# Degrees in two parts, three output buffers, and products of zeros in the build of a graph kernel

## The chip, the cores and the metric

The kernel runs on one core of one Trainium2 chip. A core has engines that run their own instruction streams and wait for each other by semaphores: PE (TensorE: products of matrices, preceded by loads of weights, PEld), DVE (VectorE), ACT (ScalarE), POOL (GpSimd) and SP (SyncE, which here only issues transfers). The metric is the time of one execution on the device in microseconds (us).

## The reference, cut to what matters

There are 3125 nodes with 128 features and 100000 edges, the targets sorted. Ten stages follow one another: a graph convolution (GCN), two SAGE layers, four GRU steps, two more GCN layers, with normalised rows between blocks. All of them use the same sum over edges. The part that the change touches is the scaling by degrees:

```
deg  = segment_sum(ones, dst + self loops)        # 1 + number of edges into a node
dinv = deg ** -0.5
out  = dinv[d] * sum over edges (dinv[s] * (x @ W)[s]) + b     # GCN; SAGE divides by max(deg, 1)
x    = layernorm(x + block(x))                                 # the last of these is the output
```

## The kernel before, in words

**The build.** The kernel first counts the edges into a dense matrix of 3125 by 3125 fp16 numbers that stays in SBUF (`counts`, seen as `AT`), and then each of the nine stages that follow is a dense product with it. The targets are cut into windows of five nodes (W), eight windows make a quad of windows (QW), and there are 79 quads (NQ; the last has one window). A slot is one product on PE of up to 125 edges: two one-hot matrices, made by DVE, give the counts of the window in PSUM. Eight slots are a row of slots (SB), four rows a turn (32 slots), four turns a group; 34 turns are run, 32 of them in a loop of eight groups and two in a short loop behind it.

- PE, `add_up` (L967 to L995): at the head of a turn it loads the words of that turn's address table from SBUF into registers (L978), and eight more ahead of the fourth row (L983). Each row waits for its one-hot matrices (`hot_ready`) and for cleared PSUM (`zeroed`), then runs eight products (L994), each of which counts `slots_done`. Once in a group PE also makes the table of the next group (L932 to L939, `tables`) and turns its keys (L949 and L950, `turn_keys`).
- DVE, `hot` (L639 to L646): one instruction (L644) makes the one-hot matrices of a row; there are four buffers, one for each row of a turn, so DVE may start on a row when PE has done that row of the turn before (`slots_done`). Between them stand the small steps of the next group (L575 to L606).
- ACT, `keep` and `clear` (L1162, L1168): a quad whose slots are done is copied from PSUM into `counts`, then its PSUM is cleared; there are three such buffers (RING). Row 125 of the PSUM tile holds the column sums, the degrees, because the one-hot matrices carry a column of ones.

**Between the build and the first stage.** When all 79 quads are kept (`win_kept`), SP brings the degrees, one row of `counts`, into 25 partitions (`DEGR`, L329), PE turns them into 25 columns (L1014), DVE and ACT make `dinv` and `s1` (L716 to L720, the root on ACT at L1190). Ahead of that, DVE works out power-of-two scales from bounds (L673 to L688, which wait for a root on ACT at L1187 that stands behind the last `keep` in ACT's order) and adds self loops to the diagonal (`loops`, L703, seven blocks). Stage 0 (`prep`) then makes, block by block (seven blocks of four or three chunks of 125 nodes), `x * dinv` (L766), the fp16 upper part of it (L740) and the remainder (L741), all on DVE. PE's first stage starts with the first block (`parts_done`), at L1036 (`spmm`); each block of columns is 25 chunks, two products for each (upper part and remainder).

**The last stage (`gcn2`).** PE makes the aggregate of block b (L1036), ACT copies it (L1212), PE multiplies by the weights (`dense`, L1067), DVE scales (L802), normalises (L730 to L735) and SP stores the block (L383). Ahead of each block, DVE's `rest` (L841, L842) fills the block's output buffer with the residual. There are two buffers (`U2`), so `rest` of block b waits until block b-2 is stored. In DVE's order `rest` of block b+1 stands ahead of the scaling of block b, and `dense` of block b waits for the scaling of block b-1 (`dense_free`).

Of the kernel before, what the change touches and what calls it, by code (L numbers as in the profile page):

```python
# [24 lines left out]
W = 5  # L25
# [26 lines left out]
def chunks_of(b):  # L52
    return BLOCKS[b]

def build(nc, x_d, dst_d, edges_d, w0_d, b0_d, a_d, w1lt_d, b1_d, w1rt_d, w2lt_d, b2_d, w2rt_d,
# [8 lines left out]
    with ExitStack() as ctx:  # L65
# [32 lines left out]
        RX = at(O_XS, CPB * D, F32, P).rearrange("p (c f) -> p c f", f=D)  # L98
        U2 = [at(o, CPB * D, F32, P).rearrange("p (c f) -> p c f", f=D) for o in (O_U, O_PA + 12800)]
        XALL = at(O_PB, NC * D, F32, P).rearrange("p (c f) -> p c f", f=D)  # L100
        WA = at(O_W, D)
# [13 lines left out]
        small = {}  # L115
        for name, cnt in (("dinv", NC), ("s1", NC), ("sd", NC), ("mv", 2 * CPB), ("rs", CPB), ("ab", 1),
                          ("gb", 6), ("st", 6 * CPB), ("sq", 3), ("mx", 3), ("sc", 3), ("si", 3), ("bd", 3), ("bc", 2)):
            small[name] = at(o, cnt)
            o += cnt * 4
        dinv, s1, sd = (small[k][0:P] for k in ("dinv", "s1", "sd"))  # L120
        mv = small["mv"][0:P].rearrange("p (c t) -> p c t", t=2)
# [6 lines left out]
        EPSC = at(o + 256, 1, F32, P)  # L128
        DEGR = at(0, N, F16, NC)

# [75 lines left out]
        names = (  # L206
            "edges_in pairs_in chunk_step chunks_ready nokey_ready ekey_ready ekey_stored wpack_in vectors_in x_in deg_in wc_kept rows_kept "

# [8 lines left out]
            "cmp_done tables_mm tables_read idx_ready gather_asked gather_in keys_made wk_ready ck_ready kr_mm kr_kept "  # L217
            "hot_ready slots_done zeroed build_dve win_kept "

            "deg_mm deg_plus deg_root "  # L220

# [3 lines left out]
            "sd_ready var_ready r_ready z_ready pre_n n_ready nx_ready nx_copied x2_stored0 x2_stored1 "  # L225
            "out_stored0 out_stored1 "
        ).split()
# [21 lines left out]
        for s, (kind, pin, pout) in enumerate(STAGES):  # L249
# [3 lines left out]
            for b in range(NB):  # L253
# [8 lines left out]
                if kind in ("gcn0", "sage1", "sage2", "gcn1", "gcn2"):  # L262
                    own += ["dense_free", "u_ready"]
                if kind in ("prep", "gru_last"):
                    own += ["u_ready"]
# [20 lines left out]
                if kind == "gcn2":  # L286
                    event(f"out_stored{b % 2}", k, 16)

# [13 lines left out]
        def _(sp):  # L302
# [31 lines left out]
            for s, (kind, pin, pout) in enumerate(STAGES):  # L334
# [28 lines left out]
                for b in range(NB):  # L363
# [20 lines left out]
            for i in ("out_stored0", "out_stored1"):  # L384
                sp.wait_ge(S[i], total[i])
# [58 lines left out]
        def _(dve):  # L444
# [222 lines left out]
            dve.memset(PRE, 0.0).then_inc(S["build_dve"], 1)  # L667

# [46 lines left out]
            deg = ps[7][0:P, 0:NC]  # L715
            dve.tensor_scalar(sd, deg, 1.0, None, ALU.add).then_inc(S["deg_plus"], 1)  # L716
            step(dve.tensor_scalar(s1, deg, 1.0, None, ALU.max))
            dve.reciprocal(s1, s1)
            dve.wait_ge(S["deg_root"], 1)
            step(dve.reciprocal(dinv, sd))  # L720

# [22 lines left out]
            def elem(s, b):  # L744
# [3 lines left out]
                cs = slice(c0, c0 + m)  # L748
                u, t = U2[b % 2][:, 0:m, :], T[:, 0:m, :]
                d0 = ps[2][0:P, 0:m * D].rearrange("p (c f) -> p c f", f=D)  # L750
# [5 lines left out]

                if kind in ("prep", "gcn0", "sage1", "sage2", "gcn1"):
# [6 lines left out]
                if kind == "prep":  # L764
                    wait("x_in", 16)
                    each(m, lambda j: dve.tensor_scalar(u[:, j, :], XALL[:, c0 + j, :], own(dinv, j), None, ALU.mult),  # L766
                         "u_ready")
                    split2(u, cs, pout, sc[0:P, 0:1])
                    return
                wait("stage_w", val("stage_w", s))  # L770
# [63 lines left out]
            def rest(s, b):  # L834

                m, c0 = chunks_of(b), START[b]
                cs = slice(c0, c0 + m)
                u, t = U2[b % 2][:, 0:m, :], T[:, 0:m, :]
                if b >= 2:
                    wait(f"out_stored{b % 2}", val(f"out_stored{b % 2}", s, b - 2))  # L840
                step(dve.tensor_tensor(t, PB[0][:, cs, :], PB[1][:, cs, :], ALU.add))  # L841
                each(m, lambda j: dve.scalar_tensor_tensor(u[:, j, :], t[:, j, :], sd[:, c0 + j:c0 + j + 1], BB,  # L842
                                                           ALU.mult, ALU.add))

            for s in range(NS):
                if STAGES[s][0] == "prep":
                    for b in range(NB):
                        elem(s, b)
                    continue
# [16 lines left out]
        def _(pe):  # L866
# [105 lines left out]
            def add_up(turn, turned=None):  # L972
# [6 lines left out]
                for r in range(RB):  # L979
# [155 lines left out]
        def _(act):  # L1135
# [165 lines left out]
```

## Time and profile before

| | us |
|---|---|
| median of three runs (1079.17 to 1080.14) | 1079.39 |
| the profiled execution | 1079.51 |
| its span, first to last instruction | 1077.7 |
| PE busy | 940.5 |
| DVE busy | 551.4 |
| ACT busy | 304.3 |

Times in the rows are microseconds from the span's start. In a row of a timeline stand the start, the time, engine and line, operation, shapes, the number of instructions merged in the row (x), and in brackets the idle time before it and what ended it.
### The profile page before, as it was taken

Reading aid. Unit: us, or ns where it says so; the run is one execution under the profiler, and the core shown is the slowest. Engines: PE = TensorE matmul, PEld = TensorE weight load, DVE = VectorE, ACT = ScalarE, POOL = GpSimd, SP = SyncE. Lnnn points to the kernel's source line nnn. Section 1 sums busy time; section 2 is a strip of 40 time slices with the busy share of each in tenths; the row PEclk is TensorE's granted clock in tenths of the full one; section 3 lists DMA queues with packets and bytes.
Section 4 is the critical chain, followed back from the end, with each engine's and each line's share of the span. In section 5 each row is a group of like instructions: output and inputs, shape, how many; then the busy total and the mean of one; then the engine's idle time right before and its main releaser. Section 6 shows DMA issues by size and latency. Waiting matters only on the chain.

```text
span 1077.7 us, 14988 instructions
## 1 busy us (share of the span) xinstructions
PE 940.5 (87%) x5424; PEld 566.0 (53%) x5425; DVE 551.4 (51%) x1325; ACT 304.3 (28%) x415; POOL 22.5 (2%) x38
## 2 busy tenths in 40 slices
PE   5466665554899999999999999999999999899995
PEld 4356555443456556556545544554565455456453
DVE  8599998675557432256333332331333357544454
ACT  2114779996011111111022211211221234200000
POOL 2001000000000000000000000000000000000000
PEclk9665775555899999999999999999999999999998
DMA  5200000000000000001100000000000000000001
GB/s 134 73 6 5 10 5 5 5 5 6 15 20 25 16 1 1 8 20 27 29 1 1 1 16 1 1 1 15 1 1 21 14 15 20 12 1 1 17 20 31
DMA packets 21143, 16.26 MB, mean 15 GB/s; under 512 B 1400, under 2 KB 20277, under 8 KB 21093
## 3 DMA queue, kind: packets, MB, share of 16 engines
q1 hardware_dynamic: 20340, 14.09, 4.7%
q0 software_dynamic: 752, 1.47, 0.5%
q8 instruction: 35, 0.57, 0.2%
q14 instruction: 16, 0.12, 0.0%
HBM read 10.61 MB, written 4.79 MB: 14 GB/s over the span
## 4 chain that ended last, share of the span: by engine, by line
PE 77%; DVE 10%; issue 4%; ACT 4%; DMA 3%; POOL 0%; ACTq 0%; DVEq 0%; SPq 0%
PE windows L1036 52%; PE windows L994 7%; DVE arena L644 5%; PE windows L1059 4%; PE windows L1060 4%; PE windows L1067 2%; ACT counts L1162 2%; PE windows L1062 2%; PE windows L1061 2%; ACT windows L1168 1%; DMA out<-arena 1%; PE bank L1085 1%; PE windows L1070 1%; PE bank L1095 1%; DMA arena<-counts 1%
## 5 line engine op out<-in xcount | busy, mean ns | idle before, releaser
L1036 PE MATMUL windows<-counts,arena 125*128 125x500 f16 (+1 forms) x3150 | 610.7, 353 | 5.6 <-DVE arena L741 5.6
L1036 PEld LDWEIGHTS windows<-counts,arena 125*128 125x128 f16 x3150 | 305.8, 97 | 287.6 <-issue 8.4
L994 PE MATMUL windows<-arena 125*128 125x125 f16 x1088 | 116.7, 288 | 85.5 <-DVE arena L644 50.4
L644 DVE TENSOR_TENSOR arena<-arena 125x2000 f16<-125x2000 f16 x136 | 155.5, 1198 | 21.8 <-PE windows L994 19.3
L994 PEld LDWEIGHTS windows<-arena 125*128 125x128 f16 x1088 | 99.6, 132 | 101.6 <-DVE arena L644 83.8
L1162 ACT ACTIVATE counts<-windows 126x1000 f32 (+1 forms) x78 | 79.1, 1014 | 62.0 <-PE windows L994 62.0
L740 DVE TENSOR_SCALAR arena<-bank 125x512 f16<-125x512 f32 (+1 forms) x21 | 13.3, 634 | 156.1 <-PE bank L1085 156.1
L1212 ACT ACTIVATE arena<-windows 128x500 f32<-128x500 f32 (+1 forms) x42 | 22.6, 537 | 209.3 <-PE windows L1062 129.3
L1168 ACT ACTIVATE windows<-arena 128x1000 f32<-128x1000 f32 x76 | 76.5, 1007 | 2.4
L784 DVE TENSOR_TENSOR arena<-windows,arena 125x512 f32<-125x512 f32 (+1 forms) x14 | 8.9, 634 | 86.8 <-PE windows L1070 86.8
L1059 PE MATMUL windows<-arena 128*128 128x500 f32 (+1 forms) x112 | 51.4, 540 | 1.7 <-DVE arena L811 1.6
L1060 PE MATMUL windows<-arena 128*128 128x500 f32 (+1 forms) x112 | 51.1, 537 | 0.0
L774 DVE SCALAR_TENSOR_TENSOR arena<-windows,arena 125x128 f32<-125x128 f32 x50 | 14.3, 344 | 61.3 <-PE windows L1067 61.3
L809 DVE SCALAR_TENSOR_TENSOR arena<-windows,arena 128x500 f32<-128x500 f32 (+1 forms) x28 | 19.1, 681 | 49.3 <-ACT arena L1233 48.7
L1212 ACT ACTIVATE arena<-windows,arena 128x500 f32<-128x500 f32 (+1 forms) x21 | 13.2, 627 | 109.2 <-PE windows L1067 57.9
L1067 PE MATMUL windows<-arena 128*125 128x128 f32 x250 | 39.9, 277 | 4.3 <-DVE arena L802 3.4
L1242 ACT ACTIVATE arena<-arena 125x4 f32<-125x4 f32 (+1 forms) x28 | 8.3, 297 | 117.0 <-DVE arena L731 117.0
L1067 PEld LDWEIGHTS windows<-arena 128*125 128x125 f32 x250 | 35.5, 191 | 8.8 <-issue 4.2
L1236 ACT ACTIVATE arena<-arena 128x500 f32<-128x500 f32 (+1 forms) x28 | 18.7, 667 | 57.0 <-DVE arena L811 57.0
L1060 PEld LDWEIGHTS windows<-arena 128*128 128x128 f32 x112 | 21.2, 189 | 20.8 <-issue 14.7
L1207 ACT ACTIVATE arena<-arena 128x500 f32<-128x500 f32 (+1 forms) x14 | 8.0, 574 | 82.8 <-PE windows L1070 82.8
L1059 PEld LDWEIGHTS windows<-arena 128*128 128x128 f32 x112 | 20.7, 190 | 15.9 <-issue 10.2
(252 smaller groups left out, 709.2 us busy)
## 6 DMA issues: line engine op xcount, KB each, us to landing
arena<-in_x SPq DMA_DIRECT2D x1, 1562.5 KB
arena<-in_x SPq DMA_DIRECT2D x4, 250.0 KB
x<-arena SPq DMA_DIRECT2D x4, 250.0 KB
arena<-x SPq DMA_DIRECT2D x4, 250.0 KB
out<-arena SPq DMA_DIRECT2D x4, 250.0 KB
counts<-in_edges SPq DMA_DIRECT2D x1, 781.2 KB
edge_keys<-counts SPq DMA_DIRECT2D x1, 781.2 KB
gate_weights<-counts SPq DMA_DIRECT2D x1, 768.0 KB, 8.0
```

The lines of the kernel that those rows point to most:

```text
L644: dve.tensor_tensor(LM[:, r, :, 0:P, :], IO2.rearrange("p (a n) k -> p a n k", a=1).broadcast_to([P, SB, P, 2]), key.rearrange("p (j a k) ...
L809: step(dve.scalar_tensor_tensor(r, ps[5][:, 0:q], gb[:, 5:6], r, ALU.add, ALU.mult))
L994: pe.matmul(to[i], LM[:, r, i // 2, :, i % 2], LM[:, r, SB // 2 + i // 2, 0:WC, i % 2], start=False, stop=False, skip_group_check=True).th ...
L1036: i = pe.matmul(agg, part[:, k, :], AT[:, k, o_:o_ + m], start=k == 0 and q == 0, stop=k == NC - 1 and q == len(pin) - 1)
L1059: pe.matmul(ps[2 + g][:, 0:m], WCG[:, g * D:(g + 1) * D], AG[:, 0:m], start=True, stop=False)
L1060: pe.matmul(ps[2 + g][:, 0:m], WHH[:, g * D:(g + 1) * D], xt, start=False, stop=True)
L1061: pe.matmul(ps[4][:, 0:m], WCG[:, 2 * D:3 * D], AG[:, 0:m], start=True, stop=True)
L1062: i = pe.matmul(ps[5][:, 0:m], WHH[:, 2 * D:3 * D], xt, start=True, stop=True)
L1067: i = pe.matmul(ps[2][0:P, j * D:(j + 1) * D], AG[:, j * P:(j + 1) * P], WA, start=True, stop=True)
L1162: act.activation(ATX[:, :, bass.ds(q * (QW * W), QW * W)].rearrange("p c (m d) -> p c m d", d=W), eight(half)[0:P + 1].rearrange("p m (d c ...
L1168: act.activation(eight(half), ZR.rearrange("p (a b) -> p a b", a=1).broadcast_to([128, QW, WC]), ACT.Copy).then_inc(S["zeroed"], 1)
L1212: act.activation(AG[:, 0:m], agg, ACT.Copy, scale=scale).then_inc(S["ag_ready"], 1)
```

## The change

1. In `add_up`, ahead of the eighth product of the third row 6, and of the fourth row 16, products of zeros (125 columns each, added to the place of the eighth product).
2. The degrees go in two parts: chunks 0 to 21 (FORE, six blocks) as soon as 69 quads are kept, chunks 22 to 24 after the last. The loops of the first six blocks go with the first part. The root of the bounds moves to the head of ACT's stream.
3. Stage 0 is shared: ACT makes the upper part in one step (`upper`, x times `dsc`, which is `dinv` times the scale), DVE the remainder in one step (`lower`).
4. The last stage has a third output buffer (`RX`, free by then).

```diff
-        DEGR = at(0, N, F16, NC)
+        FORE = START[NB - 1]
+        DEGR = [at(O_AG, FORE * P, F16, NC), at(28000, (NC - FORE) * P, F16, NC)]
+        U3 = [*U2, RX]
...  SP
-            sp.wait_ge(S["win_kept"], NQ)
-            sp.wait_ge(S["build_dve"], 1)
-            sp.dma_start(DEGR, counts[P:P + 1, 0:NC * N]).then_inc(S["deg_in"], 16)
+            sp.wait_ge(S["win_kept"], -(-FORE * P // (QW * W)))
+            sp.dma_start(DEGR[0], ATX[P:P + 1, :, 0:FORE * P]).then_inc(S["deg_in0"], 16)
+            sp.wait_ge(S["win_kept"], NQ)
+            sp.dma_start(DEGR[1], ATX[P:P + 1, :, FORE * P:N]).then_inc(S["deg_in1"], 16)
+            sp.wait_ge(S["deg_mm"], 2)
...
-                        sp.dma_start(ov[:, cs, :], U2[b % 2][:, 0:n, :]).then_inc(S[f"out_stored{b % 2}"], 16)
+                        sp.dma_start(ov[:, cs, :], U3[b % 3][:, 0:n, :]).then_inc(S[f"out_stored{b % 3}"], 16)
...  DVE
-            dve.wait_ge(S["win_kept"], NQ)
-            for b in range(NB):
-                loops(1, b)
-            dve.wait_ge(S["deg_mm"], 1)
-            ...
+            dve.wait_ge(S["win_kept"], -(-FORE * P // (QW * W)))
+            for b in range(NB - 1):
+                loops(1, b)
+            def degrees(h):
+                cs = (slice(0, FORE), slice(FORE, NC))[h]
+                dve.wait_ge(S["deg_mm"], h + 1)
+                deg = ps[7 - h][0:P, cs]
+                dve.tensor_scalar(sd[:, cs], deg, 1.0, None, ALU.add).then_inc(S["deg_plus"], 1)
+                step(dve.tensor_scalar(s1[:, cs], deg, 1.0, None, ALU.max))
+                dve.reciprocal(s1[:, cs], s1[:, cs])
+                dve.wait_ge(S["deg_root"], h + 1)
+                step(dve.reciprocal(dinv[:, cs], sd[:, cs]))
+                step(dve.tensor_scalar(dsc[:, cs], dinv[:, cs], sc[0:P, 0:1], None, ALU.mult), "dsc_ready")
+            def lower(b):
+                wait("upper_done", b + 1)
+                for c in range(START[b], START[b] + chunks_of(b)):
+                    i = dve.scalar_tensor_tensor(PA[1][:, c, :], XALL[:, c, :], dsc[:, c:c + 1], PA[0][:, c, :],
+                                                 ALU.mult, ALU.subtract)
+                i.then_inc(S["parts_done"], 1)
+            degrees(0)
+            dve.wait_ge(S["x_in"], 16)
+            for b in range(NB - 1):
+                lower(b)
+            degrees(1)
+            dve.wait_ge(S["win_kept"], NQ)
+            loops(1, NB - 1)
+            lower(NB - 1)
...  rest(s, b)
-                if b >= 2:
-                    wait(f"out_stored{b % 2}", val(f"out_stored{b % 2}", s, b - 2))
+                if b >= 3:
+                    wait(f"out_stored{b % 3}", val(f"out_stored{b % 3}", s, b - 3))
...  PE, add_up, row r
                     for i in range(SB):
+                        if i == SB - 1:
+                            for _ in range({RB - 2: 6, RB - 1: 16}.get(r, 0)):
+                                pe.matmul(to[i], ZZ, ZZ[:, 0:WC], start=False, stop=False, skip_group_check=True)
...  PE, behind the build
-            pe.wait_ge(S["deg_in"], 16)
-            for c in range(NC):
-                i = pe.matmul(ps[7][0:P, c:c + 1], DEGR[:, c * P:(c + 1) * P], ones[0:NC, 0:1], start=True, stop=True)
-            i.then_inc(S["deg_mm"], 1)
+            for h, (f, l) in enumerate(((0, FORE), (FORE, NC))):
+                pe.wait_ge(S[f"deg_in{h}"], 16)
+                for c in range(f, l):
+                    i = pe.matmul(ps[7 - h][0:P, c:c + 1], DEGR[h][:, (c - f) * P:(c - f + 1) * P], ones[0:NC, 0:1],
+                                  start=True, stop=True)
+                i.then_inc(S["deg_mm"], 1)
...  ACT
+            def upper(blocks):
+                for b in blocks:
+                    for c in range(START[b], START[b] + chunks_of(b)):
+                        i = act.activation(PA[0][:, c, :], XALL[:, c, :], ACT.Copy, scale=dsc[:, c:c + 1])
+                    i.then_inc(S["upper_done"], 1)
+            act.wait_ge(S["sums_done"], 1)
+            act.activation(sq, sq, ACT.Sqrt).then_inc(S["bounds_root"], 1)
             with act.Fori(0, NQ // RING - 1) as three:
...
-            act.wait_ge(S["sums_done"], 1)
-            act.activation(sq, sq, ACT.Sqrt).then_inc(S["bounds_root"], 1)
-            act.wait_ge(S["deg_plus"], 1)
-            act.activation(sd, sd, ACT.Sqrt).then_inc(S["deg_root"], 1)
+            for h, cs in enumerate((slice(0, FORE), slice(FORE, NC))):
+                if h:
+                    upper(range(NB - 1))
+                act.wait_ge(S["deg_plus"], h + 1)
+                act.activation(sd[:, cs], sd[:, cs], ACT.Sqrt).then_inc(S["deg_root"], 1)
+                act.wait_ge(S["dsc_ready"], h + 1)
+            upper((NB - 1,))
```

## Rows read from the trace of the kernel before

**Rows 1.** Stretches: length, busy PE, PEld, DVE, ACT, POOL, then PEclk, DMA share, GB/s.
```profile
54.00:172.00 118.00, 76.95 (x801) 69.39 (x798) 112.80 (x166) 67.42 (x68) 10.83 (x6) 0.65 0.03 7
172.00:262.20 90.20, 49.01 (x420) 40.38 (x420) 58.19 (x75) 85.03 (x88) 1.89 (x2) 0.52 0.01 3
```

**Rows 2.** DVE's waits from 54 to 172: total us, times, longest.
```profile
DVE arena L606 <- PE bank L950: 2.0, 3, 0.8
DVE arena L644 <- PE windows L994: 1.8, 5, 0.4
```

**Rows 3.** Timeline of the build: a group's step on DVE, products at either clock.
```profile
108.69 3.51 PE L994 MATMUL windows<-arena 125*128 125x125 f16 x32 [1.31 <-DVE arena L644]
...
133.81 0.28 DVE L601 TENSOR_SCALAR arena<-arena 128x125 f32<-128x125 f32 x1
...
150.72 1.56 PE L994 MATMUL windows<-arena 125*128 125x125 f16 x24 [1.34 <-DVE arena L644]
...
154.64 0.28 DVE L601 TENSOR_SCALAR arena<-arena 128x125 f32<-128x125 f32 x1
```

**Rows 4.** Four shorter stretches of the build, columns as in rows 1.
```profile
47.00:50.60 3.60, 3.17 (x8) 1.40 (x8) 0.53 (x3) 0.00 (x0) 0.80 (x2) 0.50 0.00 0
50.70:54.00 3.30, 0.37 (x7) 0.38 (x8) 1.63 (x2) 0.00 (x0) 0.00 (x0) 1.00 0.00 0
109.00:112.00 3.00, 3.00 (x31) 2.93 (x29) 3.00 (x3) 1.94 (x2) 0.00 (x0) 0.50 0.16 43
112.20:118.90 6.70, 2.47 (x35) 2.15 (x34) 6.36 (x8) 5.85 (x6) 0.00 (x0) 1.00 0.00 0
```

**Rows 5.** The chain of waits over the end of the build: start, us, what.
```profile
255.28 1.01 PE windows L994 x8
...
258.60 3.53 PE windows L994 x32
...
262.62 7.60 DMA arena<-counts
...
270.26 2.83 PE bank L1014 x25
...
276.28 22.93 PE windows L1036 x100
```

**Rows 6.** Timeline, DVE and ACT behind the build, and a small transfer of the last stage.
```profile
264.09 0.15 DVE L673 COPY arena<-arena 128x1 f32<-128x1 f32 x1 [6.46 <-ACT arena L1187]
266.82 2.15 DVE L703 TENSOR_TENSOR counts<-counts,arena 125x500 f16<-125x500 f16 x7
273.95 0.87 DVE L766 TENSOR_SCALAR arena<-arena 125x128 f32<-125x128 f32 x4
1005.90 0.29 DVE L852 TENSOR_TENSOR arena<-arena 128x128 f32<-128x128 f32 x1 [4.25 <-DMA arena<-gate_rows]
```

**Rows 7.** Groups by line and shape: busy us, mean ns, idle before.
```profile
L1236 ACT ACTIVATE arena<-arena 128x500 f32<-128x500 f32 x16 | 11.4, 712 | 27.1 <-DVE arena L811 27.1
L1236 ACT ACTIVATE arena<-arena 128x375 f32<-128x375 f32 x12 | 7.3, 607 | 29.8 <-DVE arena L811 29.8
```

**Rows 8.** Timeline of the last stage.
```profile
1007.17 1.14 DVE L842 SCALAR_TENSOR_TENSOR arena<-arena 125x128 f32<-125x128 f32 x4
1059.37 0.89 PE L1067 MATMUL windows<-arena 128*125 128x128 f32 x6
1060.10 4.32 PE L1036 MATMUL windows<-counts,arena 125*128 125x375 f16 x26
1064.50 0.57 ACT L1212 ACTIVATE arena<-windows,arena 128x375 f32<-128x375 f32 x1 [3.99 <-PE windows L1036]
1065.14 0.56 DVE L841 TENSOR_TENSOR arena<-arena 125x384 f32<-125x384 f16 x1 [3.46 <-DMA out<-arena]
1067.77 1.54 PE L1067 MATMUL windows<-arena 128*125 128x128 f32 x6 [3.36 <-DVE arena L802]
1070.12 0.87 DVE L802 SCALAR_TENSOR_TENSOR arena<-windows,arena 125x128 f32<-125x128 f32 x3
```

More of the change, by code:

```diff
@@ L115, in build @@
         small = {}
-        for name, cnt in (("dinv", NC), ("s1", NC), ("sd", NC), ("mv", 2 * CPB), ("rs", CPB), ("ab", 1),
+        for name, cnt in (("dinv", NC), ("s1", NC), ("sd", NC), ("dsc", NC), ("mv", 2 * CPB), ("rs", CPB), ("ab", 1),
                           ("gb", 6), ("st", 6 * CPB), ("sq", 3), ("mx", 3), ("sc", 3), ("si", 3), ("bd", 3), ("bc", 2)):
@@ L119, in build @@
             o += cnt * 4
-        dinv, s1, sd = (small[k][0:P] for k in ("dinv", "s1", "sd"))
+        dinv, s1, sd, dsc = (small[k][0:P] for k in ("dinv", "s1", "sd", "dsc"))
         mv = small["mv"][0:P].rearrange("p (c t) -> p c t", t=2)
@@ L206, in build @@
         names = (
-            "edges_in pairs_in chunk_step chunks_ready nokey_ready ekey_ready ekey_stored wpack_in vectors_in x_in deg_in wc_kept rows_kept "
+            "edges_in pairs_in chunk_step chunks_ready nokey_ready ekey_ready ekey_stored wpack_in vectors_in x_in deg_in0 deg_in1 wc_kept rows_kept "
             "consts library iota_ready col_mm wc_mm wc_done rows_mm gate_pre gate_done rows_done setup_read "
@@ L217, in build @@
             "cmp_done tables_mm tables_read idx_ready gather_asked gather_in keys_made wk_ready ck_ready kr_mm kr_kept "
-            "hot_ready slots_done zeroed build_dve win_kept "
-            "deg_mm deg_plus deg_root "
+            "hot_ready slots_done zeroed win_kept "
+            "deg_mm deg_plus deg_root dsc_ready upper_done "
             "loops_set gated stage_w rx_in rx_free parts_done agg_done ag_ready dense_done dense_free xs_ready xt_ready u_ready "
@@ L225, in build @@
             "sd_ready var_ready r_ready z_ready pre_n n_ready nx_ready nx_copied x2_stored0 x2_stored1 "
-            "out_stored0 out_stored1 "
+            "out_stored0 out_stored1 out_stored2 "
         ).split()
@@ L263, in build @@
                     own += ["dense_free", "u_ready"]
-                if kind in ("prep", "gru_last"):
+                if kind == "gru_last":
                     own += ["u_ready"]
@@ L286, in build @@
                 if kind == "gcn2":
-                    event(f"out_stored{b % 2}", k, 16)
+                    event(f"out_stored{b % 3}", k, 16)
         def val(name, s, b=None):
@@ L382, in _ @@
                         sp.wait_ge(S["u_ready"], val("u_ready", s, b))
-                        sp.dma_start(ov[:, cs, :], U2[b % 2][:, 0:n, :]).then_inc(S[f"out_stored{b % 2}"], 16)
-            for i in ("out_stored0", "out_stored1"):
+                        sp.dma_start(ov[:, cs, :], U3[b % 3][:, 0:n, :]).then_inc(S[f"out_stored{b % 3}"], 16)
+            for i in ("out_stored0", "out_stored1", "out_stored2"):
                 sp.wait_ge(S[i], total[i])
@@ L666, in _ @@
                 hot(groups * GB + i)
-            dve.memset(PRE, 0.0).then_inc(S["build_dve"], 1)
             dve.wait_ge(S["max_done"], 1)
@@ L710, in _ @@
             step(dve.memset(EPSC, EPS))
-            dve.wait_ge(S["win_kept"], NQ)
-            for b in range(NB):
-                loops(1, b)
-            dve.wait_ge(S["deg_mm"], 1)
[L715 to L720, printed above, removed]
+            dve.wait_ge(S["win_kept"], -(-FORE * P // (QW * W)))
[22 more added lines that the diff above has]
+            degrees(1)
+            dve.wait_ge(S["win_kept"], NQ)
+            loops(1, NB - 1)
+            lower(NB - 1)
+            made["parts_done"] = NB
             def each(m, fn, name=None):
@@ L748, in elem @@
                 cs = slice(c0, c0 + m)
-                u, t = U2[b % 2][:, 0:m, :], T[:, 0:m, :]
+                u, t = (U3[b % 3] if kind == "gcn2" else U2[b % 2])[:, 0:m, :], T[:, 0:m, :]
                 d0 = ps[2][0:P, 0:m * D].rearrange("p (c f) -> p c f", f=D)
@@ L755, in own @@
                     return v[:, c0 + j:c0 + j + 1]
-                if kind in ("prep", "gcn0", "sage1", "sage2", "gcn1"):
+                if kind in ("gcn0", "sage1", "sage2", "gcn1"):
                     if b >= 2:
@@ L763, in elem @@
                         wait("tf_done", before("tf_done", s, 0))
[L764 to L769, printed above, removed]
                 wait("stage_w", val("stage_w", s))
@@ L837, in rest @@
                 cs = slice(c0, c0 + m)
-                u, t = U2[b % 2][:, 0:m, :], T[:, 0:m, :]
-                if b >= 2:
-                    wait(f"out_stored{b % 2}", val(f"out_stored{b % 2}", s, b - 2))
+                u, t = U3[b % 3][:, 0:m, :], T[:, 0:m, :]
+                if b >= 3:
+                    wait(f"out_stored{b % 3}", val(f"out_stored{b % 3}", s, b - 3))
                 step(dve.tensor_tensor(t, PB[0][:, cs, :], PB[1][:, cs, :], ALU.add))
@@ L846, in _ @@
                 if STAGES[s][0] == "prep":
-                    for b in range(NB):
-                        elem(s, b)
                     continue
```

## The prediction, made before the change was run

> **What bounds the kernel now.** I read the busy table by stretches first, then the waits of DVE in the build, the timeline there, the chain of waits over the end of the build, and the timeline of the last stage. In the build two engines take turns at being the bound: up to about 172 us DVE is busy 112.8 of 118 us, from there to 262.2 ACT is busy 85.0 of 90.2 us; PE is busy 65% and 54% of these stretches, at a clock that is mostly the half one (0.65 and 0.52) [rows 1]. Then 14.15 us pass between the end of the last product of the build (258.60 + 3.53 = 262.13) and the first product of stage 1 (276.28), and the chain shows what fills them: ACT's last copy, 7.60 us of a transfer of the degrees, 25 small products, and 3.2 us of DVE [rows 5]. From there PE runs almost without a pause until 1064.42 (1060.10 + 4.32). The end hangs on DVE: ahead of the last blocks it waits some 4 us for a store (3.46 in the row shown), then works off two blocks one behind the other, while PE stands 3.36 us [rows 8].
>
> **Part 1, products of zeros.** 22 more products in each of 34 turns. A product costs 3.51 / 32 = 0.110 us at the half clock and 1.56 / 24 = 0.065 us at the full one [rows 3], so a turn of PE goes from 3.5 to 5.9 us at the half clock and from 2.1 to 3.5 us at the full one; the table and the keys of the next group come on top once in four turns. DVE's pace is (154.64 - 133.81) / 4 = 5.2 us a turn [rows 3]. So the cost depends on the clock. Do products of zeros count for it? Before the loop PE clears PSUM with six products of zeros (L963): busy 3.17 of 3.6 us at 0.50, with two short transposes behind, and the clock stood at 1.00 in the 3.3 us after that [rows 4]. I take it that they do. What holds it: after PE was busy 3.00 of 3.00 us at 0.50, the clock was 1.00 for 6.7 us, in which PE was busy 2.47, and half again after that [rows 4]. With the zeros PE would have 3.5 of 5.2 us filled at the full clock, 67% against 37% there, and at the half clock it would never be idle, which is the state ahead of each rise. So I expect the full clock in most of the stretch that DVE paces.
>
> What that gives: DVE's waits there for the turned keys, 2.0 us, go; its waits for PE behind L644, 1.8 us, I leave, since most of them are equal pauses of 0.3 to 0.4 us that a quicker PE need not shorten [rows 2]. Value -2.0, between -3.8 and 0. In the stretch that ACT paces, a window near the end fits one slot, so a turn's 32 slots are four quads of 1.9 us, 8 us; PE needs at most 5.9 of it, so ACT hides all of it. The price there: the eighth product of the fourth row is done 16 x 0.110 = 1.8 us later at most. ACT waits for the slots of a quad, but three buffers let PE be two quads, 4 us, ahead; cost 0, and if that cover is gone see the rivals. DVE waits for that product only with the fourth matrix of the next turn.
>
> The last turn has no cover: its 32 products run 3.53 us in one piece and ACT's last copy waits for all of them [rows 5]. With 54 it is 5.9 us (+2.4) at the half clock, 3.5 (0) at the full one. PE comes from the sparse stretch, with 16 zeros just before; I take the middle, +1.2.
>
> **Part 2 and 3, from the build to stage 1.** The first transfer starts when 69 quads are kept; ACT takes 85.0 / 88 = 0.97 us an instruction and two for a quad [rows 1], so ten quads before the end at 262 is near 243 us, and 7.60 us of transfer end near 250: hidden by the build. DVE's bounds, which waited until 264.09 for ACT's root [rows 6], can start when DVE has made its last matrices. That is near 258, or at most 1.8 us later, since the last matrix waits for the fourth row of the turn before; bounds, small steps and six of the seven loops take (268.97 - 264.09) - 0.3 = 4.6 us, ending by 264.4. Now the chain, counted from the end of the last product:
> - 22 of the 25 products: 22 x 2.83 / 25 = 2.5 us at the half clock, by the ratio of the products 1.5 at the full one [rows 5]; I take 2.2.
> - plus one, root, reciprocal: from 273.09 to 273.95, 0.86 us [rows 5, 6]; one more step of about 0.2 for dsc. 1.05.
> - ACT's upper part of four chunks. The trace has no such copy. An activation from SBUF with a scalar per partition takes 712 ns for 500 columns and 607 for 375, 0.84 ns a column, so 607 - 247 x 0.84 = 400 ns for 128; four make 1.6 us. Ends: the columns alone (0.11 each, 0.4) and the row of 375 (0.61 each, 2.4) [rows 7]. I take 1.6.
> - DVE's remainder of four chunks, priced by L842, 1.14 us [rows 8], and 0.15 for the waits between engines. 1.3.
>
> Together 6.1 us instead of 14.15: -8.0. Behind the waits: PE must also do the last three chunks' products before stage 1, and these wait for a second transfer, issued when the last quad is kept (262.6). It is an eighth of the first; its cost lies between nothing and 7.60. The nearest row, a transfer for which DVE stood 4.25 us [rows 6], puts its end at 266.9, before 268.2 where stage 1 would begin; at 7.60 stage 1 would start 2.4 us later. SP waits for these products with all loads of stage 1 behind it; they are used 20 us later. On DVE the second degrees, one loop and the last block queue behind six blocks; PE needs that block last.
>
> Once stage 1 runs, PE takes 22.93 / 100 x 2 = 0.46 us a chunk [rows 5]; ACT at 0.40 and DVE at 0.29 a chunk, side by side, keep ahead. The first products run at the half clock in both kernels; I leave the difference at 0, within 1 us.
>
> A rule against this sharing: the Trainium skill, "ScalarE: Activation LUTs", section "Rules for kernel authors", says to give products to VectorE rather than ScalarE. The trace gives VectorE 0.22 us for a product of 128 columns (0.87 for four) [rows 6] and 0.29 for the remainder [rows 8], 0.51 a chunk and above PE's 0.46; shared, the slower half is 0.40. By the trace the sharing is right; by the rule it would be the third rival. The same page's "What ACT_TABLE_LOAD costs" gives figures from which I estimate 0.29 us for the copy; with it the sum would be 0.4 us lower.
>
> **Part 4, the third buffer.** The residual of a block then waits for the store of three blocks back, done long before, so DVE is ready when PE is. The end is PE's: 1064.42, ACT's copy to 1065.07, a pause of 0.25 as between L802's end and L1067 there, six products 0.89 [rows 8] at the full clock, DVE's scaling at about 1066.2 instead of 1070.12. What follows stays as it is: -3.9. Ends: -3.2 if these products run in 1.54 us as now, -4.2 without the pause.
>
> **Sum.** -2.0 + 1.2 - 8.0 - 3.9 = -12.7. Against the profiled execution, 1079.51 us (its span is 1077.7, 1.8 lie around it, and the median of the runs shown is 0.12 lower), 1066.8. Terms at their ends, not all at once, give 1062 to 1072.
>
> **The rivals.**
> - *Slower: PE becomes the bound of the build.* If the zeros don't hold the clock, a turn takes 5.9 us instead of 5.2 for the 118 / 5.2 = 23 turns that DVE paces: +16, no -2.0, the last turn +2.4, the rest as forecast: about 1086. It decides from 5.6 us a turn (23 x 0.42 eats the 9.5 that the other parts leave). For it: the clock of the build is low now. Against it: rows 4.
> - *ACT is held back.* If half of the 1.8 us by which the fourth row is later reaches ACT in each of the 90.2 / 8 = 11 turns that it paces, +10: 1077. For: ACT has no idle time to lose there. Against: the buffers.
> - *ACT paces stage 1's start* (the rule above): at 0.61 us a chunk, the first block is 0.8 later and 22 chunks outlast PE's 0.46 by 3.3: 1071. For: the copy is not in the trace; against: its columns alone cost a quarter of that.
> - *The zeros change nothing before the last turn* (the keys wait for something else): 1069, inside the forecast's range.
>
> **How the numbers follow.** Forecast with the fourth rival 0.77, PE the bound 0.08, ACT held back 0.08, ACT pacing 0.07. Within 0.2% (2.2 us) counts as no change, about what a measurement of this kernel can tell. Faster: 0.77 + 0.07 + 0.06 of the ACT-held case = 0.90; same 0.02; slower 0.08. The range 1061.5 to 1073 holds the forecast and the ACT-paced case.
>
> **What would show it.** PEclk over 54 to 172 near 0.9 and no wait of DVE on the transposes: part 1 right; near 0.65 with DVE below 90% busy: the first rival. ACT idle by microseconds between copies after 172: the second. From the last product with counts to the first of stage 1 about 6 us, with the second transfer landed before it. No wait for a store at L841, and DVE's last scaling within 2 us of PE's last aggregate. A build that ends more than 4 us later than now, measured at its last product, would make the prediction wrong.

## The result, and the profile after

The change made the kernel slower: 1087.22 us (median of four runs, 1085.86 to 1088.56) against 1079.77 for the kernel before beside it, a ratio of 1.0066 [1.0048, 1.0084]. The forecast was 1066.8. The profiled execution took 1085.86 us with a span of 1084.0, 6.3 more than the span before, and that splits into four parts. The build's last product ends 18.4 us later (280.50 against 262.13); from there to the first product of stage 1 pass 5.17 us instead of 14.15 (-9.0); stage 1 to the last aggregate is 0.25 longer; and from there to the end it is 3.3 shorter. Everything behind the build came out close to the forecast. The build, which was to be a little shorter, ate it all.

The two stretches of [rows 1] in the kernel after (length, busy PE, PEld, DVE, ACT, POOL, then PEclk, DMA share, GB/s):

```profile
54.00:172.00 118.00, 80.21 (x1165) 74.63 (x1162) 103.02 (x147) 58.34 (x58) 5.92 (x5) 0.91 0.02 6
172.00:262.20 90.20, 61.01 (x661) 54.79 (x661) 59.65 (x85) 80.72 (x82) 2.83 (x3) 0.70 0.02 5
```

The clock rose, from 0.65 to 0.91 in the first stretch, as forecast, and from 0.52 to 0.70 in the second. Yet less work got done in the same time: DVE 147 instructions instead of 166, ACT 58 instead of 68. Neither is as busy as it was, so something else now sets the pace. DVE's waits in the first stretch (total us, times, longest), against 2.0 and 1.8 us in [rows 2]:

```profile
DVE arena L649 <- PE windows L1017: 8.6, 14, 1.1
DVE arena L611 <- PE bank L969: 5.8, 5, 1.3
```

DVE waits for PE, and PE is only 68% busy. What PE does with the rest is in its own timeline (start, us, line, operation, number merged, and in brackets the idle time before with what ended it):

```profile
86.93 0.57 PE L1017 MATMUL windows<-arena 125*128 125x125 f16 x7 [0.28 <-DVE arena L649]
87.34 1.05 PE L1016 MATMUL windows<-arena 128*128 128x125 f16 x16
88.23 0.22 PE L1017 MATMUL windows<-arena 125*128 125x125 f16 x1
90.02 1.47 PE L1017 MATMUL windows<-arena 125*128 125x125 f16 x23 [1.57 <-DVE arena L649]
91.33 0.49 PE L1016 MATMUL windows<-arena 128*128 128x125 f16 x6
91.67 0.22 PE L1017 MATMUL windows<-arena 125*128 125x125 f16 x1
92.19 0.57 PE L1017 MATMUL windows<-arena 125*128 125x125 f16 x7 [0.30 <-DVE arena L649]
```

The pause of 1.57 us at the head of a turn is still there, no shorter than the 1.31 and 1.34 of [rows 3]. The zeros were meant to lie under it; they lie in front of it. The bracket names DVE, but by the trace's records DVE's matrix for that row had been ready for 3.2 us; in groups two to five each matrix had been ready for 1.48 to 4.18 us when PE used it, and for 0.06 to 2.26 in the kernel before. What PE does in that pause no view lists, since loads of registers are not counted as busy; the records of PE's instruction stream have them. The load of the 28 words takes 1.87 us, the one of eight words 0.59. From the start of the first to the turn's first product pass 2.37 to 2.54 us in every turn but the very first, in all kernels that load 28 words there. In the turn shown the load starts at 87.62, when six of the sixteen zeros have started, and ends at 89.50; work on addresses follows, and the first product starts at 90.02.

Behind the build, the chain of waits (start, us, what), which answers to [rows 5]:

```profile
280.44 0.06 PE windows L1017
280.50 1.37 PE bank L1038 x22
281.90 0.18 DVE arena L724
...
282.69 0.25 DVE arena L729
282.96 1.28 ACT arena L1200 x4
...
284.38 1.15 DVE arena L735 x4
...
285.67 4.38 PE windows L1061 x12
```

The transfer of 7.60 us is gone from the chain: the 22 degree products follow the last product at once.

### The profile page after: what moved, and what is told of

Read it like the earlier page. It is cut to its first block, busy times and chain, and to the rows that moved or that the text cites. A ratio compares the mean times of both kernels' runs of the same rounds, so it can differ in the third digit from the quotient of the medians.

```text
span 1084.0 us, 16497 instructions
## 1 busy us (share of the span) xinstructions
PE 967.5 (89%) x6172; PEld 595.9 (55%) x6173; DVE 546.4 (50%) x1316; ACT 312.5 (29%) x441; POOL 18.5 (2%) x38
## 4 chain that ended last, share of the span: by engine, by line
PE 79%; DVE 8%; issue 5%; ACT 5%; DMA 1%; ACTq 1%; POOL 0%; DVEq 0%; SPq 0%
PE windows L1061 54%; PE windows L1017 5%; DVE arena L649 4%; PE windows L1084 4%; PE windows L1085 4%; PE windows L1092 2%; ACT counts L1187 2%; PE windows L1016 2%; PE windows L1087 2%; PE windows L1086 2%; ACT windows L1193 2%; PE bank L1110 1%; PE windows L1095 1%; DMA counts<-in_edges 1%; PE bank L1120 1%
## 5 line engine op out<-in xcount | busy, mean ns | idle before, releaser
L1017 PE MATMUL windows<-arena 125*128 125x125 f16 x1088 | 106.4, 250 | 75.9 <-DVE arena L649 40.6
L1017 PEld LDWEIGHTS windows<-arena 125*128 125x128 f16 x1088 | 83.0, 113 | 89.0 <-DVE arena L649 64.2
L1016 PE MATMUL windows<-arena 128*128 128x125 f16 x748 | 64.8, 246 | 0.0
L1016 PEld LDWEIGHTS windows<-arena 128*128 128x128 f16 x748 | 56.2, 113 | 0.0
L1278 ACT ACTIVATE arena<-arena 125x4 f32<-125x4 f32 (+1 forms) x28 | 8.3, 297 | 109.7 <-DVE arena L758 109.7
L1272 ACT ACTIVATE arena<-arena 128x500 f32<-128x500 f32 (+1 forms) x28 | 18.7, 667 | 56.9 <-DVE arena L832 56.9
L1085 PEld LDWEIGHTS windows<-arena 128*128 128x128 f32 x112 | 21.2, 189 | 20.8 <-issue 14.7
```

The lines of the kernel that those rows point to most:

```text
L1016: pe.matmul(to[i], ZZ, ZZ[:, 0:WC], start=False, stop=False, skip_group_check=True)
L1085: pe.matmul(ps[2 + g][:, 0:m], WHH[:, g * D:(g + 1) * D], xt, start=False, stop=True)
```

## The experiments

Theory: the zeros stand ahead of the next load in PE's instruction stream, so they delay it instead of covering it, and each turn gets longer. Rivals: another part of the change lengthens the build; the late eighth product does it, because it releases DVE's buffer and ACT's quad; the time of PE's array does it.

To compare builds I took the distances between the starts of the 34 loads of 28 words from the trace's records. Turns differ: in the first turn of a group the table products follow, in the fourth the keys are turned, two are plain. The means are over groups two to five, the sums over the first 20 distances (about the stretch that DVE paced) and the other 13:

```
kernel          plain  fourth  first    sum of 20  sum of 13
before           4.93    5.45    5.88     109.3       97.6
after            5.36    5.84    7.13     120.6      104.3
no zeros         4.83    5.48    5.63     107.6       97.9
only zeros       5.49    5.83    7.10     123.1      103.4
zeros behind     5.49    5.89    6.87     122.1      104.0
wide behind      4.90    5.58    6.11     111.8      101.1
eight behind     4.93    5.63    6.22     112.3      100.3
eight, fewer     4.95    5.49    5.43     107.9       98.1
one load more    5.60    6.21    6.10     120.6       98.1
split load       5.10    5.73    5.57     110.8       96.2
place once       4.94    5.42    5.76     108.6       97.9
```

Six kernels with the same build loop as before (before, no zeros, and four below that change other places or nothing) have sums of 20 of 107.6 to 110.2: what lies in that span says nothing.

**No zeros, only zeros.** The four lines around L1016 are taken out of the changed kernel, or put alone into the kernel before.

```
-                            for _ in range({RB - 2: 6, RB - 1: 16}.get(r, 0)):
-                                pe.matmul(to[i], ZZ, ZZ[:, 0:WC], start=False, stop=False, ...)
```

> The changed kernel without the products of zeros; all else stays. Theory (the zeros lengthen every turn of the build, because they stand ahead of the next table load in PE's order): the last product of the build ends near 262.1 us as before, not at 280.5, and the time is 1079.8 - 9.0 (gap to stage 1, 14.15 to 5.17) - 3.1 (the end) = 1067.7, within 1.5. Rival (the build is longer because of another part of the change, such as the root moved on ACT or the loops moved on DVE): it stays near 1087.

> The kernel before with the products of zeros alone. Theory: the build ends 18.4 us later, 1079.8 + 18.4 = 1098, perhaps 1 less where small products behind the build find the full clock. Rival (another part lengthens the build): 1080, or less by the 2 us of waits for turned keys.

Without zeros 1069.58 us, ratio 0.9905 [0.9891, 0.9920]; with zeros alone 1100.44, ratio 1.0188 [1.0173, 1.0203]. The first is 0.4 us outside what I had put down, the second 2.4 above. The build ends at 260.74 and 281.95. So the zeros cost all that the build lost (19.8 us at its end, 280.50 against 260.74 with the other parts and 281.95 against 262.13 without), and the other three parts together gain some 11.

**Zeros behind the eighth product, narrow and wide.** The zeros go behind the eighth product, into a part of a PSUM bank that nobody uses; then the same columns in half the instructions.

```
                         pe.matmul(to[i], LM[...], ...).then_inc(S["slots_done"], 1)
+                    for _ in range({RB - 2: 6, RB - 1: 16}.get(r, 0)):
+                        pe.matmul(ps[7 if turned is None else 6][:, 256:256 + WC], ZZ, ZZ[:, 0:WC], start=True, ...)
# wide: range({RB - 2: 3, RB - 1: 8}.get(r, 0)), 256 columns each
```

> The changed kernel with the same 6 and 16 zeros behind the eighth product instead of ahead of it (into an unused part of a PSUM bank). If what hurts is that the eighth product, and with it the release of DVE's buffer and of ACT's quad, comes late: about the time without zeros, 1068 to 1070. If what hurts is that the table load starts late (PE's sequencer gets to it only when 17 products are still to start): the load stands behind the zeros as before, so about 1087, at least 1082. Half of each would give 1077.

> As the kernel with zeros behind the eighth product, but 3 and 8 products of 256 columns instead of 6 and 16 of 125: the same columns in half the instructions. If the load is late because of the number of instructions ahead of it: 8 + 8 products fit into the 17 that the sequencer runs ahead, the load is not held, and the time is near that without zeros or, with the clock high, below it: 1064 to 1070. If PE's own time for the columns is what lengthens a turn: no better than the kernel with narrow zeros behind.

Narrow: 1088.22, ratio 1.0074 [1.0059, 1.0090], the same as the change. The eighth product is no longer late and nothing is gained, so the late release is not the cause. Wide: 1074.13, 0.9942 [0.9927, 0.9958]: most of the loss is gone, with the same columns and the highest clock of all (0.94). It is still 4 us above the 1064 to 1070 that I had put down. Its plain turns are near those without zeros (4.90 against 4.83); its first turns are not (6.11 against 5.63), and there 15 table products stand ahead of the load too. The timeline of the narrow kernel shows the pause unmoved behind the zeros:

```profile
93.65 0.62 PE L1013 MATMUL windows<-arena 125*128 125x125 f16 x8 [0.28 <-DVE arena L649]
94.10 1.05 PE L1016 MATMUL bank<-arena 128*128 128x125 f16 x16
96.74 1.07 PE L1013 MATMUL windows<-arena 125*128 125x125 f16 x16 [1.59 <-ACT windows L1191]
```

The records say when the load starts, counted from the first product of the fourth row in a plain turn: 0.34 us with 8 products (no zeros), 0.39 with 16 (wide) at either clock, but with 24 (narrow) 0.68 at the full clock and 0.92 at the half one. (Where the fourth row itself starts late, the load of the kernel without zeros comes earlier than that, down to 0.04 us ahead of the row.) In the kernel after, PE's stream gets to the load's register operations when 17 of the 24 are still to start, at either clock. So up to some 17 products queue up at little cost, and what is more must first be worked off by the array. The Trainium skill, "TensorE: Matmul & The Clock Gate", section "Architectural detail: the array is 16× 32×32, not 1× 128×128", gives TensorE's queue as 64 deep. By that, 24 products with their loads of weights (48 instructions) would not hold the stream; here it was held at 17 products, 34 instructions.

**One load more, split load.** No zeros; PE's stream gets longer, its array gets nothing. A first try issued the eight-word load twice:

> The kernel without zeros, in which PE's second register load of a turn (eight words, 0.58 us, ahead of the fourth row) is issued twice. PE's array gets no more work. Theory (PE's instruction stream, register loads included, paces the first part of the build): a turn gets up to 0.7 us longer, the loads of two plain turns stand 5.5 us apart instead of 4.83, the build ends 11 to 17 us later, and the time is 1081 to 1087. Rival (the time that products take on PE's array lengthens the turns; register loads lie beside DVE's work): 1069.6 as without zeros, at most 2 more.

It measured 1069.71 (0.9886 [0.9869, 0.9902]), but its trace holds 70 register loads on PE as without: the second load is not there. It decides nothing and serves as a repeat of the kernel without zeros. The next two load the third row's words apart and use them; the split one takes them out of the first load.

```
+                    if r == RB - 2:
+                        again = [pe.alloc_register(...) for j in range(SB)]
+                        pe.load(again, TABW[0:1, bass.ds((turn & (4 * GB - 1)) * TW + RB + r * SB, SB)])
# split: the first load is pe.load(table[0:RB + 2 * SB], ...)
```

> The kernel without zeros, in which PE loads the eight words of the third row once more, by a load of its own ahead of that row, and uses these. PE's array gets no more work. Theory (the chain of PE's instruction stream, loads and issue, paces the turns of the first part of the build): a plain turn takes 4.84 + 0.58 + 0.11 = 5.53 us from table load to table load, twenty such turns cost up to 14 us, and the time is 1080 to 1086. Rival (what lengthens a turn is time of PE's array): 1069.6.

> As the kernel with one load more, but the words of the third row are taken out of the first load (20 words instead of 28, so it should take 1.36 us instead of 1.87). Theory (the sum of PE's instruction stream counts): a plain turn takes 4.84 - 0.51 + 0.69 = 5.02 us, so 3 to 4 us slower than without zeros, 1073. Rival (the pause of PE's array at the head of a turn is what counts): 0.5 us less in each of some twenty turns, 1060 to 1066.

One load more: 1081.74, ratio 1.0009 [0.9999, 1.0019], inside what was put down, and plain turns of 5.60 (5.53 expected). Its first 20 distances add up to the same 120.6 us as with the zeros, without one product more on the array, at a lower clock (0.57), and DVE's busy time and waits look like those of the kernel after:

```profile
54.00:172.00 118.00, 76.63 (x725) 66.21 (x725) 102.31 (x147) 58.73 (x58) 6.91 (x5) 0.57 0.02 6
```

```profile
DVE arena L611 <- PE bank L969: 9.0, 5, 2.6
DVE arena L649 <- PE windows L1016: 6.0, 11, 1.1
```

So in this stretch a longer instruction stream on PE is enough to lengthen the turns, without more work on the array. In the other 13 turns the extra load costs nothing (98.1): ACT's 8 us a turn hide 0.7 us. Split load: 1069.08, 0.9889 [0.9873, 0.9906], neither of the two: the first 20 turns are longer by about the expected 3 us against no zeros, but within 1.5 of the other five with that loop, and 1.7 comes back behind; the 0.5 us less of pause brought no gain.

**Eight zeros, everywhere and not in the table turn.** Eight zeros of 125 columns behind the fourth row, nothing behind the third; then without those in the first turn of a group.

```
+                    for _ in range(zeros if r == RB - 1 else 0):      # zeros = 8
+                        pe.matmul(ps[7 if turned is None else 6][:, 256:256 + WC], ZZ, ZZ[:, 0:WC], start=True, ...)
# fewer: add_up(g * GB, zeros=0)
```

> The kernel without zeros, with 8 products of zeros (125 columns) behind the last row of a turn instead of 22. Theory (zeros cost when they don't fit into the 17 products that PE's sequencer runs ahead of its array, since the table load is then held): 8 + 8 fit, the load starts 0.3 to 0.4 us after the row's first product instead of 0.68, and the time is 1070 to 1073. Rival (each zero costs the same): 18.6 x 8 / 22 = 6.8 more than without, 1076.4.

> As the kernel with eight zeros behind the fourth row, but without them in the turn of each group that PE's table products follow. If the 5 us that eight zeros cost come from that turn (8 products, 8 zeros and 16 table products stand there ahead of the next load, more than the 17; from the row's first product to the load 1.65 us instead of 0.81): 1069.5 to 1071. If they come from all turns: 5.2 x 3/4, 1073.5.

1074.79 (0.9937 [0.9921, 0.9954]) lies between my two figures, so the theory as it stood was incomplete: 16 products fit, yet some 5 us went. Plain turns are as with the loop of before (4.93); the first turn of a group is not. There the 15 table products stand ahead of the load as well, and it starts 1.59 us after the fourth row's first product (groups two to five, on average) instead of 0.85 without zeros. The timeline of the kernel with eight zeros in every turn, in such a turn:

```profile
145.14 1.01 PE L1016 MATMUL bank<-arena 128*128 128x125 f16 x8
145.97 0.28 PE L951 MATMUL bank<-arena 125*128 125x3 f16 x5
...
148.36 1.85 PE L1013 MATMUL windows<-arena 125*128 125x125 f16 x24 [1.59 <-DVE arena L649]
```

and of the one that leaves them out there:

```profile
141.23 0.63 PE L1013 MATMUL windows<-arena 125*128 125x125 f16 x8 [0.59 <-issue]
141.70 0.27 PE L951 MATMUL bank<-arena 125*128 125x3 f16 x5
...
144.27 3.15 PE L1013 MATMUL windows<-arena 125*128 125x125 f16 x32 [1.79 <-ACT windows L1191]
```

Without them there: 1068.39, 0.9894 [0.9874, 0.9914], 1 us better than I had put down. So eight zeros in the other three turns of four fit into the queue and cost nothing; the clock is 0.80 with them, and they gain nothing that could be measured. The first stretch without zeros, and with these:

```profile
54.00:172.00 118.00, 73.38 (x805) 66.99 (x804) 113.77 (x167) 69.09 (x70) 11.83 (x6) 0.72 0.02 7
54.00:172.00 118.00, 76.29 (x932) 69.04 (x929) 114.05 (x167) 68.69 (x69) 10.82 (x6) 0.80 0.03 7
```

**Does PE's stream pace the kernel before too?** The place of a group's tables is worked out once a group, which takes two register operations out of a turn; and then with stage 0 on DVE as well (below).

```
+                base = pe.snap((g & 3) * (GB * TW), min_val=0, max_val=3 * GB * TW)
+                add_up(g * GB, words=base)
...
+                add_up(g * GB + 1, words=base + TW)
```

> The kernel without zeros, in which PE works out the place of a group's tables once a group instead of once a turn; this should take two register operations of 0.1 us each out of a turn. Theory (the chain of PE's instruction stream paces the turns): a plain turn takes 4.64 us instead of 4.84, a group 0.6 to 0.8 us less, five groups 3 to 4 us, the time 1065.5 to 1066.5. Rival (DVE, busy 113 of 118 us there, paces the groups, and PE's stream only once it is made longer): no change, 1069 to 1070.

> The place of the tables once a group, and stage 0's upper part on DVE; without zeros. The sum of the two if both hold: 3 to 4 us from the build, 0.3 from the start of stage 1: 1065 to 1066. If DVE paces the groups: 1069.

1067.64 (0.9880 [0.9861, 0.9899]) and 1068.66 (0.9894 [0.9876, 0.9912]): the first lies between my two figures (1065.5 to 1066.5, 1069 to 1070), and against 0.9905 without zeros there is no difference that can be told; the sums (108.6 and 107.9) lie in the span of the others. Some turns do take 4.71 to 4.75, but the next is longer by as much. So the rival fits here: before, DVE paces a group, as [rows 1] say, and PE's stream is about as long beside it. One load more lengthened a group by 2.3 us (21.2 to 23.5) of 4 x 0.69 = 2.8, so the slack was about half a microsecond in 21.

**The other parts, one at a time**, each on the kernel without zeros: two output buffers again; the upper part on DVE; wide zeros in the last two turns alone.

```
# two buffers
-                if b >= 3:  wait(f"out_stored{b % 3}", val(..., b - 3))
+                if b >= 2:  wait(f"out_stored{b % 2}", val(..., b - 2))
# upper on DVE, at the head of lower(b)
+                    i = dve.tensor_scalar(PA[0][:, c, :], XALL[:, c, :], dsc[:, c:c + 1], None, ALU.mult)
# wide tail: 8 wide zeros behind the fourth row if warm
+                add_up(groups * GB + i, warm=True)
```

> The kernel without zeros, with two output buffers in the last stage as before. If the third buffer is worth what the end of the spans says (from PE's last aggregate product to the end 9.98 us instead of 13.27): 1069.6 + 3.3 = 1072.9. If the wait only moves elsewhere: 1069.6.

> The kernel without zeros, with stage 0's upper part on DVE instead of ACT (DVE then makes both parts of a chunk, at 0.22 and 0.29 us). By the rows: the first block is ready 0.3 us earlier (2.0 + 0.15 instead of 1.28 + 1.15 and a wait), then DVE's 0.51 us a chunk lies above PE's 0.46, so 22 chunks come up to 1.1 us later: about 0.8 us slower, 1070.4. By the rule that products belong on VectorE: not slower, 1069.3.

> The kernel without zeros, but with 8 wide products of zeros (256 columns) behind the last row of the last two turns only. If they bring the full clock to the last turn at no cost: its 32 products take 2.8 us instead of 3.52, the degree products start 0.85 later and take 0.85 less, the first 100 products of stage 1 take 22.9 instead of 23.8: 1068.0. If the clock does not rise for so little, or the zeros hold up the last turn's table load: 1069.6 to 1071.

Two buffers: 1073.35 (0.9926 [0.9909, 0.9942]), 3.8 above the kernel without zeros and 3.6 above its repeat; the end takes 13.60 us from the last aggregate instead of 9.98, and the wait for the store is back, with PE's pause behind it:

```profile
1057.94 0.56 DVE L862 TENSOR_TENSOR arena<-arena 125x384 f32<-125x384 f16 x1 [3.45 <-DMA out<-arena]
...
1060.57 0.90 PE L1088 MATMUL windows<-arena 128*125 128x128 f32 x6 [3.35 <-DVE arena L823]
```

Upper part on DVE: 1069.14 (0.9889 [0.9872, 0.9905]), no difference that can be told, so neither my 1070.4 nor the rule's 1069.3 is decided by the time. Its timeline shows 0.88 and 1.14 us for four chunks and the first product 4.66 us behind the build instead of 5.20; the first 100 products then take 23.97 instead of 23.78, so the lag of up to 1.1 us that I had put down for the later chunks did not come:

```profile
265.19 0.88 DVE L734 TENSOR_SCALAR arena<-arena 125x128 f16<-125x128 f32 x4
...
266.10 1.14 DVE L737 SCALAR_TENSOR_TENSOR arena<-arena 125x128 f16<-125x128 f32 x4
...
267.38 5.16 PE L1059 MATMUL windows<-counts,arena 125*128 125x500 f16 x12 [1.49 <-DVE arena L737]
```

Wide tail: 1069.31 (0.9883 [0.9867, 0.9900]), no difference. Eight wide zeros do not lift the clock for the last turn, whose 32 products take 3.52 us as ever, and the second eight put off the degree products to 1.6 us behind the last product:

```profile
257.01 1.91 PE L1017 MATMUL bank<-arena 128*128 128x256 f16 x8
259.57 3.52 PE L1013 MATMUL windows<-arena 125*128 125x125 f16 x32 [0.65 <-issue]
...
264.72 1.83 PE L1039 MATMUL bank<-arena 25*125 25x1 f16 x25
```

No version is measurably faster than the change without its zeros; that one beats both kernels.

## Why the prediction was wrong

**Part 1 is the step that failed.** I took -2.0 for the build and 0 where ACT paces, with +1.2 for the last turn; measured were +18.2 and +0.2 (3.69 us for the last turn's products with their zeros, against 3.52). A build that ends more than 4 us later was my sign of being wrong; it ended 18.4 later. The clock was right: PEclk 0.91, near the 0.9 named as the sign of success. The sum built on it was wrong. "A turn of PE goes ... from 2.1 to 3.5 us at the full one" counts products on the array and sets them against DVE's 5.2 us. But a turn of PE is a chain of instructions: 2.37 us from the table load to the first product, 1.07 from the eight-word load to the row behind it, the rows between, and then the load again, together 4.83 to 4.93 us. It was nearly as long as DVE's turn before the change. The zeros do not simply lie under the load, which waits until no more than 17 products are left ahead of it. So DVE's waits for the turned keys, which were to go, rose from 2.0 to 5.8 us. Per group, 23.70 us after against 21.20 before: 2 x 0.43 in the plain turns, 0.39 in the fourth, 1.25 in the first, where the table products stand in the queue too. Seven of the eight plain turns of groups two to five run at the full clock and take 5.20 to 5.25 us, against 4.81 to 4.86 without zeros; at the full clock 0.35 of that is the later load (0.69 us after the fourth row's first product instead of 0.34). The eighth runs at the half clock, where the zeros' time on the array counts too, and takes 6.28. In the first turns 0.70 is the later load and 0.44 the six zeros of the third row: 1.46 us lie between the starts of the third and fourth rows, against 1.02 before, and the first three rows of these turns run mostly at the half clock. PE waits for DVE in none of these turns.

The rows held a warning that I passed over: the pauses of 1.31 and 1.34 us ahead of a turn's products [rows 3], put down to DVE there. The rows alone don't show what fills them: over the build of the kernel before, such pauses last 1.30 to 2.61 us. What is nearly the same at both clocks is the time from the start of the load to that first product, 2.37 to 2.53 us there, and only the records of PE's stream show that.

**"ACT hides all of it"** failed too, by 6.7 us, of which 5.1 stand in three turns with table products (9.42 us on average, before 7.72): there the load starts 2.5 us after the fourth row's first product instead of 0.8, which is the whole difference of these turns. The late eighth product, which I had weighed, plays no part: behind it the zeros cost the same.

**The slower rival**, to which I gave 0.08, named the right size, 1086, for the wrong reason, so its figure is luck: it needed a clock that stays low. Its sign, PEclk near 0.65, was not there, while DVE below 90% busy was (87%).

**Parts 2 and 3 were right:** 5.17 us instead of 14.15, forecast 6.1. The degree products took 1.37 on the chain (2.2 forecast, between the two clocks; it was the full one, and not for the zeros: in the timelines they take 1.43 with zeros, 1.46 without, and 1.43 without and with the upper part on DVE), the small steps 1.04 (1.05), ACT's copies 1.28 (1.6), DVE's remainder 1.15 and the waits between engines 0.33 (1.3 together). The second transfer had landed by 283.34, 2.45 us after its issue and ahead of stage 1. ACT's copies (four in 1.28 us; 18 in 5.36, 0.30 each, near the 0.29 that I estimated and below the 0.40 that I took) do not pace stage 1; that rival fell, and following the rule against the sharing made no difference either way.

**Part 4 was right, its size a little off:** -3.3 against -3.9, and -3.6 to -3.8 by the run with two buffers. The timeline of the last stage after shows what is late next:

```profile
1074.14 0.57 ACT L1248 ACTIVATE arena<-windows,arena 128x375 f32<-128x375 f32 x1 [6.33 <-PE windows L1061]
1074.62 0.28 ACT L1278 ACTIVATE arena<-arena 125x3 f32<-125x3 f32 x1
1074.82 0.89 PE L1092 MATMUL windows<-arena 128*125 128x128 f32 x6 [0.76 <-issue]
...
1075.22 0.86 DVE L762 TENSOR_SCALAR arena<-arena 125x128 f32<-125x128 f32 x3
...
1076.11 0.87 DVE L823 SCALAR_TENSOR_TENSOR arena<-windows,arena 125x128 f32<-125x128 f32 x3
```

The root of the block before (L1278) stands in ACT's order behind the copy that waits for PE's last aggregate. So DVE finishes that block at 1076.08 and scales the last one 2.05 us after the aggregate, where I had 1.8; the remaining 0.36 lies behind DVE's last instruction.

## What to carry to other kernels

Before filling an engine's idle time with work, find out what the idle time is: if its own instruction stream is busy there (loads of registers, addresses), work put ahead in program order only pushes that back. A clock is worth something only where the array sets the pace; here eight zeros that cost nothing raised it to 0.80 and bought nothing. When a pause always ends the same time after a load in the engine's own stream, look there before believing the releaser named.

## What the runs showed of the hardware

- A load of registers from SBUF on PE costs 0.59 us for 8 words, 1.37 for 20 and 1.87 for 28: about 0.065 us a word. The Trainium skill, "Runtime: NRT & Kernel Launch", section "Instruction fetch mechanics", gives about 0.2 us a register for such loads, which its page calls loads from HBM; these, from SBUF, cost a third.
- PE's stream ran up to 17 products, each with its load of weights, ahead of its array, at either clock; at the load of the table it was no further ahead in any turn of the traces with that load of 28 words.
- Products of zeros go with a higher granted clock: from 54 to 172 us it was 0.91 with 22 a turn (0.88 to 0.91 in the three kernels with these), 0.94 with eleven wide ones, 0.80 with eight in three turns of four and 0.77 with eight in all, and 0.57 to 0.72 without.
